# Experts' first weights loaded in the mixer's last layer, gathers for the block three on, and the mixer's context with a rank-one shift part

## The diff under test

In the mixer, the row `b Wv` of ln1's shift and the row of the key sums are made ahead of the last group of the moment (`key_row`), and their outer product goes into the accumulation of the context. `KH` is then only the scaled moment, one half from VectorE and one from ScalarE, and so is `MO`. `CT` is one product with a mask of four ones blocks. Wr and the shared expert's W1 and bias are loaded while the mixer's last layer runs, W1 into the space of Wqkv and Wo (`wide`) when that layer no longer needs them. The transposed rows of groups 0 and 1, which the mixer's last layer turns anyway, stay for the experts, unscaled. GpSimd issues the gather for block b+3, not b+2, before it stores block b. New constants, names and passing of arguments are left out here.

```diff
                 load_ff(l + 1)
-            sp.wait_ge(s["m_ksums"], DEPTH)
+            sp.dma_start(next_wr[:, :, :], chunked(next_w["Wr"])).then_inc(kept["f_small"], 16)
+            sp.dma_start(next_b1[:, 1, :], next_w["b1s"]).then_inc(kept["f_w1"], 16)
+            sp.wait_ge(s["m_moment"], DEPTH)
             sp.wait_ge(s["m_xx"], 16 * NG)
...
                 sp.dma_start(KE[:, tiles, :], xx_d[:, tiles, :]).then_inc(s[f"m_whole{g}"], 16)
+            sp.wait_ge(s["m_o_out"], PER_O * (DEPTH - 1) + 4)
+            sp.dma_start(wide[:, :].rearrange("p (k n) -> p k n", k=KC), chunked(next_w["W1s"])).then_inc(kept["f_w1"], 16)
             for g in range(NG):
                 sp.wait_ge(s[f"m_whole{g}"], 16)
+            sp.wait_ge(kept["f_small"], 16)
+            sp.wait_ge(kept["f_w1"], 32)
         @block.gpsimd
...
             p.memset(ones[:, :], 1.0).then_inc(s["m_const"], 1)
-            p.memset(CT[:, :, :], 0.0).then_inc(s["m_const"], 1)
+            p.memset(blocks[:, :], 0.0).then_inc(s["m_const"], 1)
             p.wait_ge(s["m_const"], 3)
+            for b in range(4):
+                p.memset(blocks[32 * b:32 * b + 32, 32 * b:32 * b + 32], 1.0).then_inc(s["m_blocks"], 1)
+            p.wait_ge(s["m_blocks"], 4)
             def group(a, g):
...
                     ins.then_inc(s["m_moment"], 1)
-                    pe.wait_ge(s["m_kq_act"], TILES * l + TILES)
-                    pe.wait_ge(s["m_ks"], (NG - 1) * l + NG - 1)
-                    for j in range(GT):
-                        ins = pe.matmul(pH[:, 2, 0:D], ones[0:P, :], KS[:, j, :], start=(j == 0), stop=(j == GT - 1))
-                    ins.then_inc(s["m_ksums"], 1)
+                    pe.wait_ge(s["m_key_row"], l + 1)
+                    pe.wait_ge(s["m_vbias_row"], l + 1)
+                    for m in range(KC):
+                        ins = pe.matmul(pO0[:, m:m + 1], ksr[0:1, m * 128:(m + 1) * 128], ones[0:1, 0:1], start=True, stop=True)
+                    ins.then_inc(s["m_ksum_col"], 1)
                     q_turned(NG - 1)
                     for m in range(KC):
-                        for j in range(GT):
-                            pe.matmul(pO0[:, m:m + 1], KS[:, j, m * 128:(m + 1) * 128], ones[0:P, 0:1], start=(j == 0), stop=(j == GT - 1))
-                    pe.wait_ge(s["m_kh"], KC * l + KC)
-                    for m in range(KC):
                         half = slice(m * 128, (m + 1) * 128)
+                        pe.matmul(pH[:, 3, half], vbr[0:1, half], ksr[0:1, half], start=True, stop=False)
+                        if m == 0:
+                            pe.wait_ge(s["m_kh0"], l + 1)
+                            pe.wait_ge(s["m_kh1"], l + 1)
                         for k in range(KC):
                             ins = pe.matmul(pH[:, 3, half], wqkv[:, k, 512 + m * 128:512 + (m + 1) * 128], KH[:, k, half],
-                                            start=(k == 0), stop=(k == KC - 1))
+                                            start=False, stop=(k == KC - 1))
                     ins.then_inc(s["m_ctx"], 1)
+
+            def key_row(l):
+                pe.wait_ge(s["m_kq_act"], TILES * l + TILES)
+                for k in range(KC):
+                    ins = pe.matmul(pH[0:1, 3, 0:D], ln1[:, 1, k:k + 1], wqkv[:, k, 2 * D:3 * D], start=(k == 0), stop=(k == KC - 1))
+                ins.then_inc(s["m_vbias"], 1)
+                pe.wait_ge(s["m_ks"], (NG - 1) * l + NG - 1)
+                for j in range(GT):
+                    ins = pe.matmul(pH[0:1, 2, 0:D], ones[0:P, 0:1], KS[:, j, :], start=(j == 0), stop=(j == GT - 1))
+                ins.then_inc(s["m_ksums"], 1)
             def out_rows(l, base, parity, lhs, rhs, chunks, t_out, made=None):
...
                 q_turned(3)
+                key_row(l)
                 context(l, 4, False, True, q_turned)
-                pe.wait_ge(s["m_ct"], 8 * l + 8)
+                pe.wait_ge(s["m_ct"], l + 1)
+                pe.wait_ge(s["m_rk"], l + 1)
                 pe.wait_ge(s["m_t_out"], PER_T * l + FILL_Q[4] + 2)
...
                 q_exp(4)
+                a.wait_ge(s["m_vbias"], l + 1)
+                a.activation(vbr[:, :], pH[0:1, 3, 0:D], ACT.Copy).then_inc(s["m_vbias_row"], 1)
+                a.wait_ge(s["m_ksums"], l + 1)
+                a.activation(ksr[:, :], pH[0:1, 2, 0:D], ACT.Copy).then_inc(s["m_key_row"], 1)
+                a.wait_ge(s["m_moment"], l + 1)
+                a.activation(KH[:, 1, :], pH[:, 1, 0:D], ACT.Copy, scale=ln1[:, 0, 1:2]).then_inc(s["m_kh1"], 1)
+                a.wait_ge(s["m_rk"], l + 1)
+                a.wait_ge(s["m_o_full"], PER_O * l + 2)
+                a.activation(MO[:, 1, :], pO[1], ACT.Copy, scale=rk[:, 1:2]).then_inc(s["m_o_out"], 1)
                 a.wait_ge(s["m_ff_w"], 16 * FF_DMAS * l + 16 * FF_DMAS)
...
                 q_out(3)
+                v.wait_ge(s["m_moment"], l + 1)
+                v.tensor_scalar(KH[:, 0, :], pH[:, 0, 0:D], ln1[:, 0, 0:1], None, ALU.mult).then_inc(s["m_kh0"], 1)
+                v.wait_ge(s["m_ksum_col"], l + 1)
+                v.reciprocal(rk[:, :], pO0[:, 0:KC]).then_inc(s["m_rk"], 1)
                 q_out(4)
-                v.wait_ge(s["m_ksums"], l + 1)
-                for k in range(KC):
-                    v.tensor_scalar(KB[:, k, :], pH[:, 2, 0:D], ln1[:, 1, k:k + 1], None, ALU.mult).then_inc(s["m_kb"], 1)
-                v.wait_ge(s["m_moment"], l + 1)
-                v.wait_ge(s["m_kb"], KC * l + KC)
-                v.sem_inc(s["m_k_seen"], 1)
-                for k in range(KC):
-                    v.scalar_tensor_tensor(out=KH[:, k, :], in0=pH[:, k, 0:D], scalar=ln1[:, 0, k:k + 1], in1=KB[:, k, :],
-                                           op0=ALU.mult, op1=ALU.add).then_inc(s["m_kh"], 1)
+                v.wait_ge(s["m_blocks"], 4)
                 v.wait_ge(s["m_ctx"], l + 1)
-                v.reciprocal(rk[:, :], pO0[:, 0:KC]).then_inc(s["m_rk"], 1)
-                for m in range(KC):
-                    for b in range(4):
-                        r = slice(32 * b, 32 * b + 32)
-                        v.tensor_copy(CT[r, m, 32 * b:32 * b + 32], pH[r, 3, m * 128 + 32 * b:m * 128 + 32 * b + 32]).then_inc(s["m_ct"], 1)
+                v.tensor_tensor(CT[:, :, :], pH[:, 3, 0:D].rearrange("p (m n) -> p m n", m=KC), blocks[:, :].unsqueeze(1).broadcast_to([128, KC, 128]),
+                                ALU.mult).then_inc(s["m_ct"], 1)
                 v.wait_ge(s["m_rk"], l + 1)
-                for m in range(KC):
-                    v.wait_ge(s["m_o_full"], PER_O * l + m + 1)
-                    v.tensor_scalar(MO[:, m, :], pO[m], rk[:, m:m + 1], None, ALU.mult).then_inc(s["m_o_out"], 1)
+                v.wait_ge(s["m_o_full"], PER_O * l + 1)
+                v.tensor_scalar(MO[:, 0, :], pO[0], rk[:, 0:1], None, ALU.mult).then_inc(s["m_o_out"], 1)
                 v.wait_ge(s["m_ff_w"], 16 * FF_DMAS * l + 16 * FF_DMAS)
...
                                          in_=Y[:, h, r, :], in_offset=None).then_inc(s[f"f_y{h}"], 16)
-            fetch(0, 0)
-            fetch(1, 1)
+            for b in range(3):
+                fetch(b, b % 2)
             for b in range(BLOCKS):
-                if b + 2 < BLOCKS:
-                    fetch(b + 2, b % 2)
+                if b + 3 < BLOCKS:
+                    fetch(b + 3, 1 - b % 2)
                 store(b, b % 2)
...
             pL = pH[:, 0:3, :].rearrange("p b (j q) -> p (b j) q", q=128)
-            for g in range(NG):
-                if g:
-                    pe.wait_ge(s["f_t_out"], g)
+            for n, g in enumerate(range(2, NG)):
+                if n:
+                    pe.wait_ge(s["f_t_out"], n)
                 for k in range(KC):
...
                 ins.then_inc(s["f_t_full"], 1)
-                if g == 1:
-                    pe.wait_ge(s["f_small"], 16)
-                if g:
-                    logits(g - 1)
-            pe.wait_ge(s["f_t_out"], NG)
+                if n == 0:
+                    pe.wait_ge(kept["f_small"], 16)
+                    logits(0)
+                logits(g - 1)
+            pe.wait_ge(s["f_t_out"], NG - 2)
             logits(NG - 1).then_inc(s["f_logits"], 1)
...
             v.sem_inc(s["f_xgt"], 2)
-            for g in range(NG):
-                v.wait_ge(s["f_t_full"], g + 1)
+            for n, g in enumerate(range(2, NG)):
+                v.wait_ge(s["f_t_full"], n + 1)
                 for k in range(KC):
...
-                    ln1_out(l + 1, g)
+                    ln1_out(l + 1, g, None if last else ln1)
...
-            sp.dma_start(wr[:, :, :], chunked(w["Wr"])).then_inc(s["f_small"], 16)
-            load(1, w["W1s"], w["b1s"])
             sp.dma_start(b2s[:, :], w["b2s"].unsqueeze(0).broadcast_to([P, D])).then_inc(s["f_b2s"], 16)
```

(43 more changed lines are left out.)

## What the kernel has to compute

```python
def _linear_attn(x, Wq, Wk, Wv, Wo, bo):          # in each of 4 layers, on x = layernorm(x) * g + b
    q = softmax(split(x @ Wq) * scale, axis=-1)
    k = softmax(split(x @ Wk) * scale, axis=-2)   # over the 3125 rows
    v = split(x @ Wv)
    context = einsum('bhnd,bhne->bhde', k, v)
    out = einsum('bhnd,bhde->bhne', q, context)
    return out.transpose(0, 2, 1, 3).reshape(b, n, dm) @ Wo + bo
...
shared = gelu(x @ W1s + b1s) @ W2s + b2s
rw = softmax(x @ Wr); topw, topi = top_k(rw, 2)
h = gelu(einsum('bsd,edf->bsef', x, W1p) + b1p)   # each row needs only its two experts
priv = einsum('bsef,efd->bsed', h, W2p) + b2p
```

## Where the time went without the edit

| what | value |
| --- | --- |
| median of the runs | 3507.93 us |
| the profiled execution: time, span | 3499.44 us, 3497.7 us |
| TensorE (PE) busy, share of the span | 3073.5 us, 88% |
| VectorE (DVE), ScalarE (ACT), GpSimd (POOL) busy | 53%, 43%, 34% |
| third layer: last group of the moment starts, first product with MO starts | 2291.16, 2309.22 us |
| the same: key sums as rows (L383), transposes of the last queries (L355), key sums as columns (L388) | 2.32, 1.23, 2.29 us |
| a product with MO later on (L407, four instructions) | 1.03 us |
| PE clock, 2295 to 2300, 2300 to 2305, 2305 to 2310, 2310 to 2315 us | 1.00, 0.72, 0.50, 0.76 |
| experts: first PE work, first work with W1s | 2819.26, 2857.30 us |
| the same: one group of transposes (L2146) after the first, its wait for the copies | 2.34, 1.62 us |
| PE clock, 2819 to 2858 us | 0.50 |
| PE waits for gathers (L2200) | 16.8 us, 7 times, longest 3.1 |
| rows of a paired block (L2182, 32 instructions) | 7.17 us |

### Profiler output for the unedited kernel

The page is one execution under the profiler, slowest core; times in us unless marked ns, Lnnn a source line. Parts: engine busy times, 40 slices in busy tenths (PEclk is TensorE's granted clock), DMA queues, the critical chain, the costliest instruction groups (busy, mean ns, idle before and its releaser), DMA issues. The chain is left out here.

```text
span 3497.7 us, 50934 instructions
## 1 busy us (share of the span) xinstructions
PE 3073.5 (88%) x13664; PEld 2436.7 (70%) x13665; DVE 1846.8 (53%) x3691; ACT 1502.1 (43%) x4920; POOL 1198.3 (34%) x1148
## 2 busy tenths in 40 slices
PE   6688888888888888885899999999989989999889
PEld 4456555666656565654788777777877878888778
DVE  5666676676667767676643744554374433111002
ACT  2177677676767767655222322312222211222222
POOL 4566566666666566500410410120020001222210
PEclk9799999999999999897999999999999979999999
DMA  8566665656666556633110101000100052333441
GB/s 231 144 149 149 147 151 148 149 145 144 145 148 147 147 147 151 139 93 98 30 30 32 28 19 36 27 8 10 31 37 1 1 159 81 118 118 117 124 128 40
DMA packets 288631, 345.09 MB, mean 99 GB/s; under 512 B 155177, under 2 KB 213656, under 8 KB 284513
## 3 DMA queue, kind: packets, MB, share of 16 engines
q1 hardware_dynamic: 232813, 174.79, 19.1%
q0 software_dynamic: 53632, 157.89, 17.6%
q10 hardware_dynamic: 2064, 10.81, 1.0%
HBM read 298.03 MB, written 44.37 MB: 98 GB/s over the span
## 5 line engine op out<-in xcount | busy, mean ns | idle before, releaser
L1447 POOL DMA_INDIRECT a_g<-xl_d,a_ix x480 | 473.6, 987 | 294.8 <-issue 123.3
L1481 PE MATMUL b_pM<-b_m,b_oh 128*112 128x281 f32 x1680 | 493.6, 436 | 52.5 <-DVE g_acc L1621 29.9
L1576 ACT ACTIVATE b_m<-a_g,c_pcx 128x64 f32<-128x64 f32 x1856 | 456.1, 333 | 6.6 <-issue 6.4
L1481 PEld LDWEIGHTS b_pM<-b_m,b_oh 128*112 128x112 f32 x1680 | 309.5, 191 | 182.5 <-issue 96.5
L1447 POOL DMA_INDIRECT XS<-xl_d,a_ix x344 | 337.1, 980 | 204.0 <-issue 87.9
L1614 DVE SCALAR_TENSOR_TENSOR a_r<-a_pS,g_attx 128x528 f32<-128x528 f32 x420 | 287.4, 700 | 202.2 <-remote 113.7
L2266 ACT ACTIVATE f_hid<-f_pH,f_b 128x256 f32<-128x256 f32 (+3 forms) x360 | 162.6, 452 | 459.0 <-PE f_pH L2160 452.7
L1576 ACT ACTIVATE b_m<-XS,c_pcx 128x64 f32<-128x64 f32 x1424 | 348.7, 333 | 0.1
L430 PE MATMUL m_pH<-m_h,m_w 128*128 128x313 f32 (+1 forms) x1280 | 342.3, 426 | 4.5 <-DVE m_h L581 4.5
L125 POOL TENSOR_TENSOR m_rstd<-m_ve,m_mhalf 125x5 f32<-125x5 f32 x41 | 48.0, 1171 | 825.7 <-DVE m_ve L111 825.7
L1467 PE MATMUL a_pS<-g_xr,a_lt 128*128 x840 | 282.7, 420 | 32.0 <-issue 14.7
(11 more groups left out here) (402 smaller groups left out, 4835.7 us busy)
## 6 DMA issues: line engine op xcount, KB each, us to landing
a_db<-dl_d SPq DMA_DIRECT2D x212, 224.0 KB
f_w<-in_ffn_W1p SPq DMA_DIRECT2D x32, 1024.0 KB
m_w<-in_mix_W SPq DMA_DIRECT2D x8, 1024.0 KB
f_w<-in_ffn_W2p SPq DMA_DIRECT2D x8, 1024.0 KB
a_g<-xl_d,a_ix POOLq DMA_INDIRECT x480
a_lt<-eat_d SPq DMA_DIRECT2D x214, 32.0 KB
eat_d<-a_stage SPq DMA_DIRECT2D x15, 448.0 KB
ea_d<-a_stage SPq DMA_DIRECT2D x15, 448.0 KB
```

The costliest lines, as they stand in the source:

```text
L1447: p.indirect_dma_start(out=gathered(t)[:, j, :], out_offset=None, in_=xl_d, in_offset=bass.IndirectOffsetOnAxis(ap=IX[:, t // BSTEPS, n:n ...
L1481: ins = pe.matmul(pM[0:WN, h, 0:MW], OH[:, b, j, :], M[:, b, j, :], start=(j == 2 * h), stop=(j == 2 * h + 1))
L1576: ins = a.activation(m[:, j, part], gathered(ts)[:, j, part], ACT.Copy, scale=of[:, first + j, h, 0:1])
```

## Measured

Faster: a run takes 2.1% less time than it did.

The changed kernel takes 3435.18 us (median of 8 runs, 3430.27 to 3440.05) where the kernel before took 3508.56 (median of 8, 3501.96 to 3515.16): a ratio of 0.9793, 95% interval 0.9781 to 0.9806, or 73 us less, by the interval 68 to 77.

What follows compares the result with a forecast made beforehand. The prediction took the tensor engine, through its idle time and clock, to carry the time; 20 us (mixer's context) + 11 (start of the experts) + 22 (gathers) = 53 us, giving 3455 us, 8 times in 10 within 3437 to 3474.

Steps and rivals of the forecast that it cites:

- the mixer's context: Mixer, four layers: key sum made ahead, rank-one shift, split KH and MO, masked CT save 5 us each, 20 us.
- the start of the experts: Experts' logits and transposes: two of five transpose groups, the Wr wait and a second copy wait go, 11 us.
- the gathers: Eight single blocks: gathers issued one block earlier remove 16.8 us of waits and about 6 of the clock, 22 us.
- the clock that falls behind them: Single blocks: rows after a gather wait take 5.40 instead of 3.71 us; about 6 us comes back.
- the paired blocks don't wait: Paired blocks: PE never waits for a gather there, so the gather term counts only the single blocks.
- an earlier first product with MO: Mixer's context: with the new order, MO's first product begins about 4.6 us earlier in each layer.
- little for the clock: Mixer's context: about 1.4 us more comes back if the clock holds; 5 us per layer was taken.
- two groups of transposes: Start of the experts: two of five groups of transposes go, 4.2 us, 2.1 us each.
- the wait for Wr: Start of the experts: PE's 4.8 us wait for Wr goes.
- a wait for a copy: Start of the experts: PE's second wait for a copy goes, 1.6 us.
- The way to the other side: Earlier gathers delay weight loads of 24 paired blocks, 2.4 us each, 58 us in all, giving 3535 us; slower: chance 0.02.

## Looking back

### Why the direction was right and the size too small

The prediction added 20 us for the mixer's context, 11 for the start of the experts and 22 for the gathers, 53 in all; 73 were measured.

**The main cause.** Issuing the gathers one block earlier is the largest part of the gain: alone it took 35.2 us off (3526.93 to 3491.69, interval 26 to 45), and the kernel with all the rest of the change but this gained 32.4. In the traces of the two kernels the blocks, where it acts, give 36.7 of 65.7 us. In the eight single blocks TensorE had waited 16.8 us for gathers; with the gathers early the stretch fell from 101.2 to 68.4 us, with no wait left.

**Where the time of the gathers had gone.** GpSimd issued the gather for two blocks on behind the store of the previous block, and that store waits for that block's rows, the products with W2. Between those rows and the transposes that need the gather, TensorE has one hidden layer to do, the products with W1: 7.07 us for a paired block of 256 rows, where the gather still came in time, and 3.73 us for a single block of 128, where it did not. The trace before shows one issued at 3316.87 us, done at 3317.86, and the transposes it feeds starting at 3320.79:

```profile
3316.87 0.99 POOL L2112 DMA_INDIRECT f_work<-nr_d,f_get  x1 [0.30 <-issue]
```

What the gather takes after its issue, 2.9 us, can only be hidden. The Trainium skill, "DMA: Bandwidth & Descriptors", section "Anatomy of one DMA", gives about 2.0 us as the fixed cost of one transfer, mostly completion, and 436 GB/s for the data, which for the 128 KB of 128 rows makes an estimate of 2.3 us. The trace's 2.9 us are 0.6 more than that.

**The step that failed: the size of the gather term.** The prediction put it at 22 us, 16.8 of waits and about 6 for the clock that falls behind them. The traces show 37 (32.9 in the single blocks, 3.9 in the paired ones). The single blocks before and after (window, length, busy us and instructions of PE, PEld, DVE, ACT, POOL, then PE clock, DMA share, GB/s):

```profile
3270.39:3371.63 101.24, 81.20 (x449) 70.97 (x448) 7.64 (x18) 23.89 (x65) 16.69 (x17) 0.90 0.39 116
```

```profile
3246.21:3314.58 68.37, 68.37 (x450) 63.82 (x448) 7.64 (x18) 23.42 (x65) 15.67 (x16) 1.00 0.54 170
```

So 20.0 us were idle, the 16.8 and 3.2 between transposes and rows that the prediction left out, though two such gaps (0.48 and 0.47 us) stood in the rows it read; and 12.8 us were work stretched, not 6. Some 10 of these are rows at the lower clock: rows that take 3.62 us at full clock took 4.9 to 5.4 in five of the single blocks, and a paired block's took 8.86 instead of 7.07, with a mean granted clock of 0.67 to 0.80 while they ran. Most of the rest is lost where neighbouring groups, which otherwise overlap by 0.16 us, were kept apart by the waits. The prediction counted the waits and guessed the drag behind them, when the stretch's length against its work at full clock was there to be worked out.

**What the 3.2 us and the paired blocks have in common.** The prediction said that the paired blocks don't wait, and gave them nothing. Most were still about 14.39 us long before, and all 14.25 after, though only two waits of the paired stretch before are gone, 0.6 us together. With the early gather for the single blocks alone, the paired ones kept 332.3 us against 329.0 with all gathers early; so the late gathers cost them this. The cause is TensorE's sequencer: it reads the expert's number for the rows only behind its wait for the gather. In 29 of the 32 blocks before, that read starts 0.15 or 0.16 us after the gather has landed, and in 28 of these the rows start 0.86 to 1.03 us behind the start of the read; in a paired block that is a little too late for the rows to follow the transposes at once, in a single block it leaves the gap of about 0.5 us. With the gathers early the read starts 2.4 to 2.6 us ahead of the transposes (1.04 in the single blocks behind the first), and both losses are gone.

**The mixer's context: the sum right, its parts not.** The prediction took 5 us for each of four layers, 4.6 of them for an earlier first product with MO and little for the clock, 20 in all; the mixer fell from 1200.4 to 1182.1 us in the two traces, 18.3. With the old context put back into the changed kernel it took 1198.0 us, with the new context and the old order of the gathers 1178.2. Counted from the transposes ahead of the last group of the moment, that product begins 2.9 to 3.8 us earlier in the four layers, 13.2 in all and not 18.4; in the third layer from 2290.10 to 2309.22 us before and from 2290.21 to 2305.65 after:

```profile
2290.10 1.23 PE L355 MATMUL m_pT<-ident,m_hid 125*128 125x125 f32 x10
```

```profile
2290.21 1.23 PE L365 MATMUL m_pT<-ident,m_hid 125*128 125x125 f32 x10
```

The other 5.0 us came behind it, most of them in the second and third layers, where the clock held: there the distance from the last group to the product is 11.1 and 11.2 us, and 12.0 in the first and fourth, where the clock fell and the next rows were slow too. Two misses nearly cancelled, so that the 20 us are in part luck.

**The start of the experts: right.** 11 us were forecast from two groups of transposes, the wait for Wr and a wait for a copy; 38.0 fell to 26.9, and the clock stayed at 0.50 as forecast. The wait for Wr was 4.8 us in the trace that the prediction used, and 8.1 and 8.3 in two kernels with the old start on the second chip, where the start fell from 41.4 and 41.5 to 26.9 us.

**The way to the other side did not come.** The fear was that earlier gathers would hold up the weight loads of the paired blocks, for 3535 us in all. No wait for weights appeared there or in the single blocks. The share of time in which the DMA engines are busy stayed at 0.37 in the paired blocks; in the single ones, now shorter, it rose from 0.39 to 0.54.

**What the sum leaves.** The stages behind graph attention gain 65.7 us in the two traces, the medians 73 (68 to 77), so some 8 us are open. The traces are single executions. Graph attention, which the change does not touch, took 1618.9 us in one and 1628.1 in the other; on the second chip it took 1649.3 and 1646.1 in two kernels with the old mixer and experts, 1651.5 and 1647.8 in two with parts of the change, so no gain shows there. Over all traces the mixer with the old context took 1197.7 to 1200.8 us and with the new one 1178.2 to 1182.1, and the old start 38.0 to 41.5. Between the far ends of these, mixer and start gain 37 us and not 29.4, which would make up the 8; that they are there was not shown.

### What to carry to other kernels

Price a stretch with waits in it by its whole length against its work at full clock, not by the sum of the waits: here 16.8 us of gather waits came with a loss of 32.9 us. Where a queue issues a load behind a store that waits for another block's result, look at the shortest blocks first, and issue one block earlier if the buffers allow it; here that cost nothing, as the load's slot was already free and GpSimd issued it 0.30 us after the store. Look also at what an engine's sequencer has to do behind a wait: a register read there runs late even where the engine itself shows no wait. Putting the read ahead of the wait would be another way, which no run here tried. A chain of short operations between two matrix products is worth moving ahead as whole rows where it comes back in every layer: here it brought the product behind it forward by 2.9 to 3.8 us each time.

### What was not expected of the hardware

The clock behind a wait of TensorE is not settled by the wait's length: after 2.47 us the same rows took 5.40 us in one run, at a mean granted clock of 0.67, and after 2.53 us they took 3.72 in another, at 1.00. In the context of the mixer, the same work at the same distance kept the full clock in two layers and lost it in the other two, with the mean over five microseconds at 1.00 in one and 0.61 in the other. The Trainium skill, "TensorE: Matmul & The Clock Gate", section "HAM oscillation — how this bites in real kernels", says that waits for DMA that are longer than the short stretches of matrix work between them make each next stretch begin at the low clock. The single blocks before agree in most of their blocks (4.9 to 5.4 us instead of 3.62), with the exceptions above, although their waits (1.7 to 3.1 us) are shorter than the 7 us of work between them.

A gather that arrives in time for the transposes can still cost TensorE something that no wait shows. A paired block with the gather issued two blocks ahead was mostly 14.39 us long and with three 14.25, because the sequencer's read of the expert's number (0.30 us, and 0.94 us or more from its start to the rows) began only 0.15 us after the gather had landed. The rows then started up to 0.5 us later behind the transposes and took 7.17 instead of 7.07 us.
